# A four-layer transformer kernel: attention and MLP units in turns instead of phase after phase

### What is the reference?

```python
x_norm = modulate(_ln(x), shift_a, scale_a)
q, k, v = jnp.split(x_norm @ W_qkv + b_qkv, 3, axis=-1)          # then 16 heads of 8
attn_w = jax.nn.softmax(jnp.einsum('bhqd,bhkd->bhqk', q, k) * scale, axis=-1)
attn_out = jnp.einsum('bhqk,bhkd->bhqd', attn_w, v)              # heads joined again
x = x + gate_a[:, None] * (attn_out @ W_proj + b_proj)
...
q_c = _ln(x) @ W_qc + b_qc
k_c, v_c = jnp.split(_ln(context) @ W_kvc + b_kvc, 2, axis=-1)
...
x = x + c_attn_out
x_norm2 = modulate(_ln(x), shift_m, scale_m)
h = jax.nn.gelu(x_norm2 @ W_mlp1 + b_mlp1)                       # 128 -> 512
x = x + gate_m[:, None] * (h @ W_mlp2 + b_mlp2)                  # 512 -> 128
```

### What does the change do?

A list ORDER now says which unit stands in which place. The first places hold units of self attention alone, then the kinds mix, until places take turns self, cross, MLP, where the self unit is of the next layer for a group whose MLP unit came before. There are 99 places, of which three near the end are empty. Self and cross units keep their places in the pipeline. An MLP unit's rows are normalised one step before its turn in place of five, and transposed and scaled in its own step. The moments get two buffers, and waits that had counted units count what ORDER says.

```diff
+CYCLE = KINDS * GROUPS
+GAP = {SELF: 8, CROSS: 8, MLP: 4}
+
+def slot(phase, group):
+    layer, kind = divmod(phase, KINDS)
+    return CYCLE * layer + KINDS * group + (0, 10, 14)[kind]
+
+def ordered():
+    order, at, done = [], [None] * GROUPS, [0] * GROUPS
+    while min(done) < len(PHASES):
+        ready = [g for g in range(GROUPS) if done[g] < len(PHASES) and
+                 (done[g] == 0 or len(order) - at[g] >= GAP[PHASES[done[g]]["kind"]])]
+        g = min(ready, key=lambda g: slot(done[g], g), default=None)
+        if g is None:
+            order.append(None)
+            continue
+        at[g] = len(order)
+        order.append((done[g], g))
+        done[g] += 1
+    return order
...
-        self.number, self.p, self.i = n, PHASES[n // GROUPS], n % GROUPS
+        self.number, (self.phase, self.i) = n, ORDER[n]
+        self.p = PHASES[self.phase]
...
+        self.ahead, self.stat = [u if attending(u) else None for u in (self.ahead, self.stat)]
+        self.mlp = self.now if self.now and not attending(self.now) else None
+        self.nextmlp = self.soon if self.soon and not attending(self.soon) else None
...
-        MV = sb("MV", [N, GB, 2])
+        MV = sb("MV", [N, 2, GB, 2])
...
                 if now:
                     probabilities(s.now, 0)
+                elif s.mlp:
+                    normed(s.mlp)
                 if old:
                     divided(s.old)
...
                 if attending(s.split):
                     third_part(s.split)
+                if s.nextmlp:
+                    normalise(s.nextmlp)
...
-                wait(dve, "xn_ready", n)
+                wait(dve, "xn_ready", n - 1)
                 for b in range(GB):
-                    last = dve.bn_aggr(MV[:, b, :], ST[:, b, :])
+                    last = dve.bn_aggr(MV[:, n % 2, b, :], ST[:, b, :])
...
                 if scored:
                     maxima(s.next, 2)
+                if s.nextmlp:
+                    stats(s.nextmlp)
                 if s.stat:
                     stats(s.stat)
...
                 scored = attending(s.next)
+                if s.mlp:
+                    normed(s.mlp, s)
                 if now:
                     shifted(s.now, 0)
```

More of the change, by code:

```diff
@@ L76 @@
 NMOD, NGATE, NBIAS, NLAYER, NROPE = 10, 7, 8, 4, 3
-UNITS = GROUPS * len(PHASES)
+KINDS = len(set(p["kind"] for p in PHASES))
+CYCLE = KINDS * GROUPS
[16 more added lines that the diff above has]
+    return order
+ORDER = ordered()
+UNITS = len(ORDER)
+FIRST, LAST = -6, UNITS + 1
+PLACE = {u: n for n, u in enumerate(ORDER) if u is not None}
 SORTS = dict(
@@ L84 @@
 )
-BEFORE = {k: np.cumsum([0] + [int(f(PHASES[n // GROUPS])) for n in range(UNITS)]).tolist() for k, f in SORTS.items()}
+BEFORE = {k: np.cumsum([0] + [int(u is not None and f(PHASES[u[0]])) for u in ORDER]).tolist()
+          for k, f in SORTS.items()}
 def before(sort, n):
@@ L100, in __init__ @@
         self.turned = self.p["rope"] is not None
-        self.par = n % 2
+        self.par = self.n() % 2
+        self.before = PLACE.get((self.phase - 1, self.i))
+        self.opens = all(PLACE[self.phase, g] >= n for g in range(GROUPS))
         a = before("att", n)
@@ L112, in static, with attending @@
 def static(n):
-    return Unit(n) if 0 <= n < UNITS else None
+    return Unit(n) if 0 <= n < UNITS and ORDER[n] is not None else None
+def attending(u):
+    return u is not None and u.attends
 class Step:
@@ L122, in __init__, with normed_by @@
         self.next, self.load, self.split, self.ahead, self.stat = [static(n + k) for k in (2, 3, 4, 5, 6)]
-FIRST, LAST = -6, UNITS + 1
-def attending(u):
-    return u is not None and u.attends
+        self.ahead, self.stat = [u if attending(u) else None for u in (self.ahead, self.stat)]
+        self.mlp = self.now if self.now and not attending(self.now) else None
+        self.nextmlp = self.soon if self.soon and not attending(self.soon) else None
 def steps(lo, hi):
     return [Step(n) for n in range(lo, hi + 1)]
+NORMS = [u.number for s in steps(FIRST, LAST) for u in (s.mlp, s.ahead) if u]
+RANK = {n: k for k, n in enumerate(NORMS)}
+NORMED = np.cumsum([sum(u is not None for u in (s.mlp, s.ahead)) for s in steps(FIRST, LAST)]).tolist()
+def normed_by(n):
+    return NORMED[n - FIRST] if n >= FIRST else 0
 WQ, WK, WV, WO, CQ, CK, CV, CO, W1, W2, WEND = np.cumsum([0, D, D, D, D, D, D, D, D, FF, FF]).tolist()
@@ L386, in normed @@
             def normed(u):
-                wait(act, "xnt_psum", u.n() + 1)
+                rank = RANK[u.number]
+                wait(act, "xnt_psum", rank + 1)
                 for b in range(GB):
-                    row = GB * u.n() + b
-                    last = act.activation(XNT[:, u.number % XBUFS, b * N:b * N + N], XBX[:, b * N:b * N + N],
+                    row = B * u.phase + u.seq(b)
+                    last = act.activation(XNT[:, rank % XBUFS, b * N:b * N + N], XBX[:, b * N:b * N + N],
                                           ACT.Identity, bias=shifts[:, row:row + 1], scale=scales[:, row:row + 1])
@@ L531, in normalise @@
             def normalise(u):
-                n = u.n()
+                n = RANK[u.number]
+                mv = MV[:, n % 2, :, :]
                 wait(pool, "ln_moments", n + 1)
-                pool.tensor_scalar(VE[:, :], MV[:, :, 1], EPSILON[u.p["eps"]], None, ALU.add).then_inc(S["var_eps"], 1)
+                pool.tensor_scalar(VE[:, :], mv[:, :, 1], EPSILON[u.p["eps"]], None, ALU.add).then_inc(S["var_eps"], 1)
                 wait(pool, "var_eps", n + 1)
@@ L539, in normalise @@
                 for b in range(GB):
-                    last = pool.tensor_scalar(XN[:, b, :], X[:, u.seq(b), :], MV[:, b, 0:1], RSTD[:, b:b + 1],
+                    last = pool.tensor_scalar(XN[:, b, :], X[:, u.seq(b), :], mv[:, b, 0:1], RSTD[:, b:b + 1],
                                               ALU.subtract, ALU.mult)
@@ L640, in stats @@
             def stats(u):
-                n = u.n()
-                wait(dve, "x_ready", n + 1)
+                n = RANK[u.number]
+                wait(dve, "x_ready", u.i + 1 if u.before is None else GROUPS + before("unit", u.before) + 1)
                 wait(dve, "ln_moments", n)
@@ L668, in v_tiles @@
                 wait(dve, "o_psum", 2 * (a - 1))
-                k = u.n("att") // GROUPS
+                k = 2 * u.layer + u.kind
                 v = QKV[0:u.T, :].rearrange("p (b c) -> p b c", b=GB)
@@ L801, in m_transpose @@
                     wait(pe, "rope_parts", 2 * (s.split.n("rope") + 1))
-                elif not attending(s.split):
-                    wait(pe, "xnt_ready", before("unit", s.n + 5))
+                wait(pe, "xnt_ready", RANK[s.mlp.number] + 1 if s.mlp else normed_by(s.n - 1))
+                wait(pe, "mt_ready", u.n("att"))
                 wait(pe, "neg_ready", u.n("att") + 1)
@@ L807, in normed @@
             def normed(u, s):
-                if attending(s.soon):
-                    wait(pe, "mt_ready", s.soon.n("att") + 1)
-                elif attending(s.split) and s.split.turned:
+                rank = RANK[u.number]
+                if attending(s.split) and s.split.turned:
                     wait(pe, "rope_parts", 2 * (s.split.n("rope") + 1))
-                else:
-                    wait(pe, "xnt_ready", u.n())
-                wait(pe, "xn_ready", u.n() + 1)
+                wait(pe, "mt_ready", before("att", s.n + (1 if u is s.mlp else 2)))
+                wait(pe, "xnt_ready", rank)
+                wait(pe, "xn_ready", rank + 1)
                 for b in range(GB):
@@ L826, in project_v @@
                 for b in range(GB):
-                    src = XNT[:, u.number % XBUFS, b * N:b * N + N] if u.kind == SELF else context(u, b, 1)
+                    src = XNT[:, RANK[u.number] % XBUFS, b * N:b * N + N] if u.kind == SELF else context(u, b, 1)
                     last = mm(QKV[0:u.T, b * D:b * D + D], src, wl(u.layer, weights(u)[2]))
@@ L832, in project_qk @@
                 wq, wk = [wl(u.layer, k) for k in weights(u)[:2]]
-                x, end = XNT[:, u.number % XBUFS, :], width(u)
+                x, end = XNT[:, RANK[u.number] % XBUFS, :], width(u)
                 src = x if u.kind == SELF else context(u, 0, GB)
@@ L836, in project_qk @@
                 wait(pe, "rest1", u.n("att"))
-                if u.i == 0:
+                if u.opens:
                     pe.wait_ge(w_in[u.layer], 16)
@@ L846, in project_qk @@
                     mm(QK[:, TOK:end], wk, src)
-                wait(pe, "xnt_ready", u.n() + 1)
+                wait(pe, "xnt_ready", RANK[u.number] + 1)
                 last = mm(QK[:, 0:TOK], wq, x)
@@ L946, in hidden @@
                     last = mm(SS[:, pair, half * TOK:half * TOK + TOK], wl(u.layer, W1 + c * D),
-                              XNT[:, u.number % XBUFS, :])
+                              XNT[:, RANK[u.number] % XBUFS, :])
                 last.then_inc(S["h_psum"], 1)
```

### Where does the old version spend its time?

How to read it: one execution, slowest core, us unless ns; L and a number is a source line. 1 busy time by engine, 2 the same in 40 slices (tenths; PEclk the granted TensorE clock), 3 DMA queues, 4 the chain that set the end, 5 groups by cost and what they waited for, 6 DMA issues and landing times.

```text
span 902.9 us, 27205 instructions
## 1 busy us (share of the span) xinstructions
PE 768.8 (85%) x10716; PEld 569.3 (63%) x10716; DVE 558.9 (62%) x1424; ACT 530.8 (59%) x940; POOL 466.1 (52%) x761
## 2 busy tenths in 40 slices
PE   1564999999868988998878988889879999999987
PEld 1343766667656766766666766667766655666667
DVE  6663996644327887665258998765347676566521
ACT  0133877655654777678536677567644455677763
POOL 2542775434574656545656544544554354455563
PEclk9999998755999999789989999999999999999999
DMA  9188877750046788670057767761046557678212
GB/s 309 53 190 277 201 186 165 145 116 3 13 119 183 191 181 186 149 156 6 19 148 174 168 150 157 152 146 24 1 106 159 129 128 146 136 165 165 44 28 72
DMA packets 147202, 118.41 MB, mean 131 GB/s; under 512 B 39572, under 2 KB 133093, under 8 KB 146565
## 3 DMA queue, kind: packets, MB, share of 16 engines
q1 hardware_dynamic: 137771, 86.92, 40.1%
q10 hardware_dynamic: 9306, 29.76, 14.4%
HBM read 69.17 MB, written 46.42 MB: 128 GB/s over the span
## 4 chain that ended last, share of the span: by engine, by line
PE 51%; DMA 20%; ACT 8%; DVE 6%; SPq 6%; issue 4%; POOL 4%; ACTq 1%; POOLq 0%; DVEq 0%
DMA QKH<-MT 14%; PE SS L785 12%; PE O L785 11%; PE P L785 8%; PE SC L785 7%; PE QK L785 5%; ACT PR L441 3%; DMA QKH<-parts 3%; DMA parts<-PT 3%; PE P L930 3%; SPq L309 2%; PE P L924 2%; PE XB L816 2%; DVE QKH L597 2%; SPq L315 1%
## 5 line engine op out<-in xcount | busy, mean ns | idle before, releaser
L712 DVE TENSOR_REDUCE MX<-SC 128x8 f32<-128x1024 f32 (+1 forms) x256 | 257.8, 1007 | 152.1 <-PE SC L785 149.0
L441 ACT ACTIVATE PR<-SS 128x1024 f32<-128x1024 f32 (+1 forms) x224 | 227.9, 1018 | 103.7 <-PE SS L785 102.7
L540 POOL TENSOR_SCALAR XN<-X,MV,RSTD 128x128 f32<-128x128 f32 x192 | 157.2, 827 | 10.5 <-PE XB L816 0.5
L785 PE MATMUL SS<-QKH 50*77 50x128 bf16 (+1 forms) x2048 | 111.0, 231 | 51.5 <-DMA QKH<-MT 39.3
L785 PEld LDWEIGHTS SS<-QKH 50*77 50x77 bf16 (+1 forms) x2048 | 67.2, 109 | 117.6 <-issue 56.8
L558 POOL TENSOR_TENSOR X<-X,YT 128x256 f32<-128x256 f32 x96 | 69.7, 726 | 110.2 <-DVE YT L663 62.1
L785 PE MATMUL O<-PR,VXA 77*32 77x128 f32 (+1 forms) x3072 | 118.1, 290 | 3.7 <-ACT PR L441 2.6
L785 PE MATMUL SC<-QKH 48*128 48x77 bf16 (+1 forms) x2048 | 96.8, 218 | 15.9 <-DVE MX L712 9.8
L390 ACT ACTIVATE XNT<-XB,LSH,LSC 128x128 f32<-128x128 f32 x192 | 76.7, 452 | 45.1 <-PE XB L816 44.9
L555 POOL TENSOR_TENSOR YT<-YT,GATE 128x256 f32<-128x256 f32 x56 | 40.7, 726 | 113.1 <-DVE YT L663 73.1
L785 PEld LDWEIGHTS O<-PR,VXA 77*32 77x32 f32 (+1 forms) x3072 | 81.4, 115 | 23.1 <-issue 14.8
(11 more groups left out here) (109 smaller groups left out, 1236.1 us busy)
## 6 DMA issues: line engine op xcount, KB each, us to landing
QKH<-parts SPq DMA_DIRECT2D x64, 384.0 KB, 5.2
QKH<-parts ACTq DMA_DIRECT2D x64, 384.0 KB, 5.5
parts<-PT SPq DMA_DIRECT2D x96, 192.0 KB, 2.8
parts<-PT SPq DMA_DIRECT2D x96, 128.0 KB, 3.2
GATE<-gate_rows SPq DMA_DIRECT2D x56, 128.0 KB, 3.6
parts<-PT SPq DMA_DIRECT2D x96, 64.0 KB, 3.2
W<-in_w SPq DMA_DIRECT2D x4, 1024.0 KB, 8.1
parts<-PT SPq DMA_DIRECT2D x32, 115.5 KB, 3.1
```

Source lines behind the costliest of these rows:

```text
L441: act.activation(dst, SS[0:u.T, :, :], ACT.Exp, **more).then_inc(S["p_ready"], 1)
L540: last = pool.tensor_scalar(XN[:, b, :], X[:, u.seq(b), :], MV[:, b, 0:1], RSTD[:, b:b + 1], ALU.subtract, ALU.mult)
L712: dve.tensor_reduce(dst, SC[:, :, 0:HG * u.T].rearrange("p s (j k) -> p s j k", j=HG), AX.X, ALU.max)\
L785: return pe.matmul(o, l, r, start=start, stop=stop, **more)
```

### How fast was the old version?

| | |
|---|---|
| median of 3 runs | 912.09 us (898.33 to 915.39) |
| the profiled execution's own time | 904.84 us |
| its span | 902.9 us |
| mean granted TensorE clock | 0.943 |
| TensorE (matmul) busy | 768.8 us, 85% |
| VectorE busy | 558.9 us, 62% |
| ScalarE busy | 530.8 us, 59% |
| GpSimd busy | 466.1 us, 52% |
| DMA queues q1 and q10, share of 16 engines | 40.1% and 14.4% |
| chain that ended last | PE 51%, DMA 20%, ACT 8%, DVE 6% |

### What did the forecast say?

The prediction took TensorE to bound the kernel before. Its terms: 912 - 45 (idle time) - 15 (clock) + 25 (table loads) + 5 (thin end of the order) = 882 us, range 845 to 925 us.

### What happened to the run time?

The edit cost 23.1% of the run time.

The kernel with turns takes 1109.93 us (median of 4 runs, 1101.86 to 1117.12). The kernel before, run beside it, takes 905.75 us. The ratio is 1.231, 95% interval 1.219 to 1.244: slower by 204 us, far outside the range of 845 to 925 us. The ratios compare fast executions with fast ones, so they can differ by a per cent from the ratio of two medians.

A forecast was written before the change was run, and what follows sets the result against it.

The forecast's parts named there:

- An MLP unit's matmuls fill gaps of ScalarE's exponentials: Mixed attention and MLP stretches: with the DMA waits going, 45 us saved of TensorE's 76 us idle (49 attention, 27 MLP).
- The DMA load falls, so the waits for the maxima's DMA go.: Scores in attention: DMA load falls towards its mean, so TensorE's 39.3 us of waits on the maxima's DMA mostly go.
- The clock may return 15 us.: Cross and MLP stretches of layers 0 and 1, clock 0.66 to 0.93: fewer stalls return 15 us.
- The short lead of an MLP unit's rows.: MLP unit's just-in-time chain, moments to hidden: open with both table loads, some 3.5 us in 28 cycles, 98 us.
- Table loads cost 25 us.: First exponential after an MLP unit: the table load delays score buffer SS, 0.9 us in each of 28 cycles.
- The slower outcome: Table loads and just-in-time chain open every cycle: 98 us against 60 gained, about 945 us; slower by over 2%: 0.19.

### Why was the prediction wrong?

**The main cause.** With the order put back to phase after phase and the rest of the change kept, the kernel takes 1.081 of the kernel before in place of 1.231: the one-by-one turns cost 0.150 of the 0.231, some 137 us. With turns by four units of a kind it took 989 us, by two 1036 and one by one 1110, so it is the short runs that cost. The step lengths in the traces give the reason: a pipeline step that holds a stage of an attention unit takes about 9 us or more even where TensorE has little to do in it. 36 such steps with under 6.5 us of work at full clock took 9.60 us on average, where the kernel before has 13 of them and 30 steps of MLP units alone at 5.99 us. With turns only 6 steps of that short kind are left. That the length of a thin step is set by chains is read from the traces; no experiment shortened one. One chain is transpose of the maxima, copy, DMA, next unit's shifted scores (6.7 us on average in the self steps between MLP turns, 7.0 before). The other is the four rounds through the one score buffer, each a 1.02 us exponential between two sets of matmuls. In the four kernels with these turns that edited other parts (table loads left out, transposes moved, useless matmuls added, maxima first) the self step kept a length of 9.3 to 10.1 us.

**"An MLP unit's matmuls fill gaps of ScalarE's exponentials" (45 us of the 76).** This step failed. I took idle shares of whole stretches and assumed that mixing averages them. In a lockstep pipeline the mix is made step by step, and it came out uneven: the self, cross and MLP steps have about 5, 10 and 8 us of TensorE work at full clock on average, and take 9.8, 13.9 and 9.9 us. TensorE idles for 3.9 us of the self step and 2.6 us of the cross step, and the lower clock adds 1.0, 1.2 and 1.9 us to the three. The three together take 33.7 us where 9.8, 9.5 and 6.0 us, 25.3 in all, were taken by steps amid their own kind.

**"The DMA load falls, so the waits for the maxima's DMA go."** The load fell (the main queue from 40.1% to 31.4%), and TensorE's wait for that DMA rose from 39.3 to 49.5 us. The time from the maxima's transpose to the scores that need its DMA stayed at about 7 us with the DMA engines less loaded, and there was less work to cover it with.

**"The clock may return 15 us."** It went the other way and doubled the loss. Some 104 of the 212 us between the spans are the same matmuls at a lower clock. Apart from one stretch at the start that both kernels have, TensorE spent 332 us at 1.2 GHz in place of 104 us, in 48 stretches where there had been 12, and 40 of them began in or less than 3 us behind a gap of 1.3 to 3.8 us. That the fall is a cost apart from the wait is shown by a run that added 13 useless matmuls to each thin self step of a kernel with the MLP rows' transposes moved back: 1042.5 us in place of 1072.4.

**"The short lead of an MLP unit's rows."** I had it only in the sentence on the slower side, at 3.5 us with the tables. With the order put back and the short lead kept, 74 us were left. In that kernel the steps amid MLP units went from 6.04 to 8.46 us, and TensorE waited 47.9 us for GpSimd's rows at the head of the step, where the kernel before waited 5.0. Moving the transposes to a later place in the step, with the turns, gave 38 us.

**"Table loads cost 25 us."** Their number (57) and length (1283 ns) were right, and with the GELU left out, so that none was needed, the kernel was 16 us faster as changed and 12 us faster with the transposes moved. The term was fair, a bit high. When the loads were gone, the wait for the exponentials fell by 27.6 us and the wait for the maxima's DMA grew by 30.4.

**Direction.** The slower outcome was named with about 945 us, from table loads and the short lead (912 - 60 + 98 is 950). Both waits are there, but the two larger items, attention steps that stay at 9 us or more and the clock, were missing from it.

**What stays open.** How the 137 us divide between idle time and clock was not isolated; the filler shows only that 30 us can be had back by clock alone. Why turns by four cost next to nothing while turns by two take 5% more is told by counts of thin and short steps, which follow the order of the times but don't give them exactly (15 and 17 thin steps for nearly equal times); a fixed price for each return to an MLP unit, some 5 us, fits as well. Which chain sets the thin step is open too. The run that transposed and copied the maxima first did not settle it: their DMA was issued only 0.7 us earlier, because SyncE first had to issue stores that waited for a cast on ScalarE. An MLP unit with the old lead inside the turns was not tried: its gap of 4 places to the cross unit does not allow it.

### What carries over to other kernels?

In a software pipeline, work out every step of the new order, with its work on the bottleneck engine and the longest chain that must fit into it. The step takes at least the larger of the two (the cross step here took 13.9 us for 10 us of work), and the average of idle shares does not show it. Where a kind of unit makes short steps (6 us here), keep it in runs, since among units with a long chain each one took 9 us or more. Where TensorE, as the bottleneck, waits for 1.3 us or more in every cycle, count on a cost beyond the wait, in the matmuls that follow at half the clock: here it was as large as the idle time, 104 and 106 us. And before a transfer is made ready earlier, look at what stands ahead of it in the queue that issues it. The Trainium skill, "ScalarE: Activation LUTs", section "Rules for kernel authors", says to group functions by table set; here the 57 loads cost 16 us, the smallest of the reasons for keeping units of a kind together.

### What did the runs show of the hardware that was not expected?

Useless matmuls made a kernel faster: 312 of them took 30 us off 1072, and cut the time at 1.2 GHz from 231 to 139 us. Waits as short as 1.3 to 2 us, repeated in every cycle of 34 us, were followed by falls of the clock. The clock on record can miss a stretch: from 35 to 90 us it says 1.00 in one trace and 0.51 in the other, where the matmuls took the same 634 ns. Taking away 57 table loads of 1283 ns gave only 16 us: the wait for a DMA, of nearly the same length, stood behind them. Copying the maxima 3.1 us earlier moved their DMA by 0.7 us, since SyncE had other transfers to issue first.
